# Silu on ScalarE itself, normalising moved to ScalarE, B and C parts in neighbouring partitions, and one PSUM bank less for C's row

### What is the reference?

```python
x_in, z = split(x @ W_in.T)                      # 512 columns each
u  = silu(causal_conv(x_in, 4 taps) + b_conv)
dt = softplus(u @ W_dt.T + b_dt); B = u @ W_B.T; C = u @ W_C.T    # 16 states
h  = exp(dt * A) * h + dt * B * u;  y = sum over states of h * C   # step by step over 4096 rows
x  = layernorm(x + (y * silu(z)) @ W_out.T)
p  = softmax(x @ router.T); the 6 best of 32 by p + bias; their p, normalised, are weights
x  = layernorm(x + sum of weight * expert(x) + shared_expert(x))
```

### Which lines change?

Both silus become one Silu of ScalarE, in place for u and out of PSUM for z; DVE's products, the scratch row of Z and the halving of weights go. The layer norm of the first block becomes x*rstd + shift on ScalarE, with the shift computed by a second GpSimd operation. `w_bc` gets a fourth copy of B and C, so that the second and third parts lie in neighbouring partitions (a copy that `sel` weighs with zero lies between): one subtraction and one cast over 64 partitions do what two of each did. C's row has one bank; PE writes the row of step s at the start of its step s, ahead of the transposes of step s-1. The freed bank `px_side` (number 2, tasks numbered from SIDE) takes LG, RK and GT, which move to other steps, one GT at a time. Six tables of steps change.

```diff
 PE_STEPS = {
-    0: [("RX", 0), ("RX", 1)], 1: [("IN", 0)], 2: [("IN", 1)], 3: [("IN", 2)], 4: [("IN", 3)],
-    5: [("LG", 1), ("Z", 0)], 6: [("Z", 1)], 7: [("Z", 2)], 8: [("Z", 3)],
-    9: [("RK", 0)], 10: [("GT", 0), ("GT", 1)], 11: [("GT", 2), ("GT", 3)],
-    12: [("BC", 0)], 14: [("DT", 0)], 16: [("DT", 1)], 18: [("DT", 2)], 20: [("DT", 3)],
+    0: [("RX", 0), ("RX", 1)], 1: [("IN", 0)], 2: [("IN", 1), ("LG", SIDE + 1)], 3: [("IN", 2)], 4: [("IN", 3)],
+    5: [("Z", 0)], 6: [("RK", SIDE), ("Z", 1)], 8: [("Z", 2)], 9: [("Z", 3)],
+    10: [("GT", SIDE)], 12: [("BC", 0), ("GT", SIDE + 1)], 14: [("DT", 0), ("GT", SIDE + 2)],
+    16: [("DT", 1), ("GT", SIDE + 3)], 18: [("DT", 2)], 20: [("DT", 3)],
     22: [("OUT", 1)], 24: [("OUT", 0)],
 ACT_STEPS = {
-    2: [("RX", 0), ("RX", 1)], 3: [("IN", 0)], 4: [("IN", 1)], 5: [("IN", 2)], 6: [("IN", 3)],
-    7: [("Z", 0)], 8: [("PROB", 0), ("Z", 1)], 9: [("Z", 2)], 10: [("Z", 3), ("TANH", 0)],
-    11: [("TANH", 1), ("TANH", 2)], 12: [("TANH", 3), ("GT", 0)], 13: [("GT", 1), ("GT", 2)], 14: [("GT", 3)],
-    15: [("BC", 0)], 17: [("DT", 0)], 18: [("ABS", 0)], 19: [("EXP", 0)], 20: [("DT", 1)], 21: [("ABS", 1)],
+    2: [("RX", 0), ("RX", 1)], 3: [("IN", 0)], 4: [("IN", 1)], 5: [("IN", 2), ("PROB", 0)], 6: [("IN", 3)],
+    8: [("Z", 0), ("Z", 1)], 10: [("SILU", 0), ("SILU", 1)], 11: [("Z", 2), ("Z", 3), ("SILU", 2), ("SILU", 3)],
+    12: [("GT", SIDE)], 14: [("GT", SIDE + 1)],
+    15: [("BC", 0)], 16: [("GT", SIDE + 2)], 17: [("DT", 0)], 18: [("ABS", 0), ("GT", SIDE + 3)], 19: [("EXP", 0)],
+    20: [("DT", 1)], 21: [("ABS", 1)],
-    26: [("EXP", 3), ("LN", 0)], 27: [("LN", 1), ("LN", 2)], 28: [("LN", 3)],
+    26: [("EXP", 3), ("LN", 0)], 27: [("LN", 1), ("LN", 2)], 28: [("LN", 3)], 30: [("NORM", 0)],
 VE_STEPS = {
-    7: [("LG", 1), ("CONV", 1)], 8: [("Z", 0), ("CONV", 2), ("CONV", 3)], 9: [("CHOOSE", 0), ("Z", 1)],
-    10: [("Z", 2)], 11: [("PLACE", 0), ("Z", 3)], 12: [("SILU", 0), ("SILU", 1)], 13: [("SILU", 2), ("SILU", 3)],
+    4: [("LG", SIDE + 1)], 6: [("CHOOSE", 0)], 7: [("CONV", 1)], 8: [("CONV", 2), ("CONV", 3)],
+    9: [("PLACE", SIDE)],
     16: [("BC", 0)], 17: [("GATE", 0)], 25: [("OUT", 1)], 27: [("OUT", 0), ("STATS", 0)],
-    28: [("SOFT", 0)], 29: [("SOFT", 1), ("SOFT", 2)], 30: [("SOFT", 3), ("NORM", 0)],
+    28: [("SOFT", 0)], 29: [("SOFT", 1), ("SOFT", 2)], 30: [("SOFT", 3)],
-SCATTERS = {12: 1, 13: 2, 14: 2, 15: 1, 16: 1, 17: 4, 18: 2, 19: 1, 20: 1, ...
+SCATTERS = {11: 1, 12: 1, 13: 1, 14: 1, 15: 1, 16: 1, 17: 2, 18: 2, 19: 1, 20: 1, 21: 1, ...
+            26: 1, 27: 1, 28: 3, 29: 1, 30: 1}
 LAST = {id(steps): last_steps(steps, more) for steps, more in (
-    (PE_STEPS, {14: [("OUT", 0)], 15: [("OUT", 1)], 20: [("RX", AGAIN), ("RX", AGAIN + 1)], 22: [("LG", AGAIN + 1)],
-                26: [("RK", AGAIN)]}),
-    (ACT_STEPS, {21: [("RX", AGAIN), ("RX", AGAIN + 1)], 24: [("PROB", AGAIN)]}),
-    (VE_STEPS, {16: [("OUT", 0)], 17: [("OUT", 1), ("STATS", 0)], 19: [("NORM", 0)], 23: [("LG", AGAIN + 1)],
-                25: [("CHOOSE", AGAIN)], 27: [("PLACE", AGAIN)]}),
+    (PE_STEPS, {18: [("OUT", 0)], 19: [("OUT", 1)], 23: [("RX", AGAIN), ("RX", AGAIN + 1)],
+                25: [("LG", SIDE + AGAIN + 1)], 28: [("RK", SIDE + AGAIN)]}),
+    (ACT_STEPS, {23: [("NORM", 0)], 25: [("RX", AGAIN), ("RX", AGAIN + 1)], 28: [("PROB", AGAIN)]}),
+    (VE_STEPS, {20: [("OUT", 0)], 21: [("OUT", 1), ("STATS", 0)], 27: [("LG", SIDE + AGAIN + 1)],
+                28: [("CHOOSE", AGAIN)], 30: [("PLACE", SIDE + AGAIN)]}),
...
+        if kind == "NORM":
+            act.wait_ge(self.rstd_done, q + 1)
+            if not (isinstance(q, int) and q < 2):
+                act.wait_ge(self.x1_stored, 16 * (q - 1) + FROM)
+                act.wait_ge(self.scattered[qpar], (q - qpar) * (8 * TS * TOPK) + 16)
+            for t in range(TS):
+                act.activation(self.x1[:, qpar, t, 0:D], self.xr[:, t, :], ACT.Identity, bias=self.shift[:, t:t + 1],
+                               scale=self.rstd[:, t:t + 1]).then_inc(self.x1_done, 1)
...
-            pool.tensor_tensor(self.rstd[:], self.var[:], self.half_c[:], ALU.pow).then_inc(self.rstd_done, 1)
+            pool.tensor_tensor(self.rstd[:], self.var[:], self.half_c[:], ALU.pow).then_inc(self.pow_done, 1)
+            pool.wait_ge(self.pow_done, q + 1)
+            pool.tensor_tensor(self.shift[:], self.minus[:], self.rstd[:], ALU.mult).then_inc(self.rstd_done, 1)
...
+            ve.tensor_scalar(self.minus[:], mv[:, :, 0], -1.0, None, ALU.mult)
...
-        cb_ps = ctx.enter_context(nc.psum_tensor("cb_ps", [P, 2, CH], F32))
+        cb_ps = ctx.enter_context(nc.psum_tensor("cb_ps", [P, CH], F32))
+        after.banks.append(ctx.enter_context(nc.psum_tensor("px_side", [P, CH], F32))[:])
...
-                wait(sp, tanh_z, TS * (q - 1))
+                wait(sp, zg_done, TS * (q - 1))
...
-                wait(pe, hc_done, SW * c + s - 1)
-                pe.matmul(cb_ps[:, s % 2, :], sel[:, NST + n:NST + n + 1].to_broadcast([3 * BC, P]), bc3[:, par, :],
+                wait(pe, hc_done, SW * c + s)
+                pe.matmul(cb_ps[:], sel[:, NST + n:NST + n + 1].to_broadcast([4 * BC, P]), bc3[:, par, :],
...
                 for s in range(SW):
+                    spread_c(c, s, par)
                     if s > 0:
                         sum_states(c, s - 1)
                     elif behind:
                         sum_states(c - 1, SW - 1)
-                    if s + 1 < SW:
-                        spread_c(c, s + 1, par)
-                    elif ahead:
-                        spread_c(c + 1, 0, 1 - par)
...
+                elif kind == "SILU":
                     act.wait_ge(conv_step, KI * (TAPS - 1) * q + KI * (TAPS - 2) + m + 1)
-                    act.activation(scr[:, m, :], u_sb[:, m, :], ACT.Tanh).then_inc(tanh_u, 1)
+                    act.activation(u_sb[:, m, :], u_sb[:, m, :], ACT.Silu).then_inc(u_done, 1)
                 elif kind == "BC":
+                    wait(act, dt_done, KI * q)
...
                 elif kind == "Z":
-                    if m > 0:
-                        act.wait_ge(px_free[1 - b], before + 1)
-                    act.activation(thz[:], px[:, b, :], ACT.Tanh).then_inc(tanh_z, 1)
+                    wait(act, g_done, 2 * TS * q)
+                    act.activation(zg[:, m, :], px[:, b, :], ACT.Silu).then_inc(px_free[b], 1)
+                    act.wait_ge(px_free[b], i + 1)
+                    act.sem_inc(zg_done, 1)
...
                     if ahead and s == SW - 1:
-                        if behind:
-                            pool.wait_ge(after.x1_done, TS * c)
                         times_u(c + 1, 1 - par, 0)
...
+                lo, lo2 = slice(2 * BC, 4 * BC), slice(3 * BC, 4 * BC)
                 ve.wait_ge(bc_hi, q + 1)
-                for r in (lo, lo2):
-                    last = ve.tensor_tensor(bcr[r], px[r, b, :], bc3[r, par, :], ALU.subtract)
-                last.then_inc(px_free[b], 1)
+                ve.tensor_tensor(bcr[lo], px[lo, b, :], bc3[lo, par, :], ALU.subtract).then_inc(px_free[b], 1)
                 ve.wait_ge(px_free[b], i + 1)
-                for r in (lo, lo2):
-                    last = ve.tensor_copy(bc3[r, par, :], bcr[r])
-                last.then_inc(bc_step, 1)
+                ve.tensor_copy(bc3[lo, par, :], bcr[lo]).then_inc(bc_step, 1)
```

More of the change, by code:

```diff
@@ L123, in bank @@
 def bank(use):
-    return (use[1] + (use[0] == "DT")) % 2
+    return 2 if use[1] >= SIDE else (use[1] + (use[0] == "DT")) % 2
 def tasks(steps, s, ahead, behind, late):
@@ L173, in transposes_of @@
     if u[0] == "OUT":
[L174 to L177, removed]
+        of = [("GT", KI - 2), ("GT", KI - 1)] if isinstance(c, str) else [("GT", SIDE + KI - 1)]
+    elif u[0] == "LG":
+        of = [("RX", u[1] % SIDE - 1 + v) for v in (0, 1)]
+    else:
+        return None
+    return [(bank(v), use_no(v, c, when)) for v in of]
 def wait(eng, sem, value):
@@ L251, in __init__ @@
         self.s_route = sem("routing_constants_landed")
-        self.px_full = [sem(f"px_full{i}") for i in range(2)]
-        self.px_free = [sem(f"px_free{i}") for i in range(2)]
+        self.px_full = [sem(f"px_full{i}") for i in range(3)]
+        self.px_free = [sem(f"px_free{i}") for i in range(3)]
         self.g_done = sem("g_done")
@@ L292, in tensor_use @@
         b = bank(u)
-        px = self.px
+        px = self.banks[b]
         if kind == "GT" and m == 0:
@@ L298, in tensor_use @@
         if kind in ("OUT", "LG"):
-            for v in (0, 1):
-                pe.wait_ge(self.px_free[v], before[v] + 1)
+            for v, use in before:
+                pe.wait_ge(self.px_free[v], use + 1)
         if kind == "RK":
@@ L329, in tensor_use @@
                 for n, (lhsT, rhs) in enumerate(terms):
-                    mm = pe.matmul(px[:, b, t * E:(t + 1) * E], lhsT[:], rhs, start=(n == 0 and t == 0),
```

(20 more changed lines are left out.)

89 lines of the change are left out of this document (36 added, 53 removed).

### Where does the old version spend its time?

The page is one execution under the profiler, slowest core; times in us unless marked ns, Lnnn a source line. Parts: engine busy times, 40 slices in busy tenths (PEclk is TensorE's granted clock), DMA queues, the critical chain, the costliest instruction groups (busy, mean ns, idle before and its releaser), DMA issues. The chain is left out here.

```text
span 1861.5 us, 25470 instructions
## 1 busy us (share of the span) xinstructions
PE 1328.4 (71%) x5905; PEld 915.7 (49%) x5906; DVE 1509.2 (81%) x2863; ACT 808.3 (43%) x1660; POOL 1161.5 (62%) x782
## 2 busy tenths in 40 slices
PE   4666767757667566676775856655789999999792
PEld 1334434534434444443452444444477777777551
DVE  3699999999999999999999998883355555555597
ACT  2736546535644644643653553321133333333232
POOL 0545645749748857865974974856455555555698
PEclk8768679679688778877867966756899999999996
DMA  6202002103202302301310320208955555555676
GB/s 217 79 16 70 29 17 69 40 23 109 79 12 92 109 1 76 107 29 42 122 47 11 112 77 4 81 24 311 285 168 160 167 162 170 160 167 162 239 255 209
DMA packets 114360, 200.48 MB, mean 108 GB/s; under 512 B 17378, under 2 KB 76516, under 8 KB 114276
## 3 DMA queue, kind: packets, MB, share of 16 engines
q1 hardware_dynamic: 93252, 133.41, 23.1%
q0 software_dynamic: 21024, 66.09, 9.9%
HBM read 124.73 MB, written 74.71 MB: 107 GB/s over the span
## 5 line engine op out<-in xcount | busy, mean ns | idle before, releaser
L849 POOL TENSOR_TENSOR dbu<-dtu,bb 128x1024 f32<-128x1024 f32 x256 | 603.6, 2359 | 331.9 <-DVE hc L950 320.9
L941 DVE TENSOR_TENSOR_SCAN h<-da_ps,carry,dbu 128x512 f32<-128x512 f32 x512 | 627.7, 1267 | 28.0 <-ACT da_ps L784 21.3
L685 PE MATMUL y_ps<-identity,hc 128*128 128x128 f32 x2048 | 362.7, 335 | 296.5 <-DVE hc L950 296.2
L685 PEld LDWEIGHTS y_ps<-identity,hc 128*128 128x128 f32 x2048 | 297.4, 173 | 463.1 <-DVE hc L950 416.7
L784 ACT ACTIVATE da_ps<-dt,a_neg 128x512 f32<-128x512 f32 x512 | 348.9, 682 | 279.0 <-DVE h L941 277.2
L1375 POOL DMA_INDIRECT results<-g,place x224 | 214.9, 959 | 203.4 <-issue 123.2
L950 DVE TENSOR_TENSOR hc<-h,cb_ps 128x1024 f32<-128x1024 f32 x256 | 307.6, 1202 | 1.2 <-DVE masks L489 0.6
L375 POOL DMA_INDIRECT expert_rows<-x,rows_at x192 | 193.1, 1006 | 83.8 <-issue 43.3
L1271 PE MATMUL ps<-wgu,gT 128*128 x896 | 233.6, 384 | 0.8 <-DVE gT L1490 0.8
L1490 DVE TENSOR_TENSOR gT<-xr,ps 128x128 f32<-128x128 f32 x224 | 64.4, 288 | 124.9 <-ACT xr L1333 122.6
L1271 PEld LDWEIGHTS ps<-wgu,gT 128*128 128x128 f32 x896 | 153.7, 192 | 13.9 <-issue 1.5
(11 more groups left out here) (157 smaller groups left out, 1791.6 us busy)
## 6 DMA issues: line engine op xcount, KB each, us to landing
xg<-expert_rows SPq DMA_DIRECT2D x224, 160.0 KB
bb<-b_rows SPq DMA_DIRECT2D x128, 256.0 KB, 3.3
wgu<-results SPq DMA_DIRECT2D x32, 768.0 KB, 4.4
wgu<-guT_d SPq DMA_DIRECT2D x8, 1024.0 KB, 13.2
expert_rows<-pads POOLq DMA_DIRECT2D x2, 2560.0 KB
xT<-xT_d SPq DMA_DIRECT2D x8, 512.0 KB, 3.7
xr<-x_d SPq DMA_DIRECT2D x8, 512.0 KB, 4.9
x_rows<-x SPq DMA_DIRECT2D x8, 512.0 KB
```

Source lines behind the costliest of these rows:

```text
L685: mm = pe.matmul(y_ps[:, t, m * P:(m + 1) * P], hc[:, s % 2, m, t * P:(t + 1) * P], ident[:], is_transpose=True, start=(s % NST == 0 and m ...
L849: pool.tensor_tensor(dbu[:, s % 2], dtu[:, MH * half:MH * (half + 1), :], bb[:, n, :].unsqueeze(1).to_broadcast([P, MH, CH]), ALU.mult).th ...
L941: ve.tensor_tensor_scan(h[:, s % HR, m, :], da_ps[:, m, :], dbu[:, s % 2, m, :], carry[:, n, m0 + m:m0 + m + 1], ALU.mult, ALU.add).then_i ...
```

### What were the times without the change?

| | |
|---|---|
| Median of 3 runs | 1861.81 us (1861.18 to 4665.98) |
| The profiled execution: its time, its span | 1863.7 us, 1861.5 us |
| Mean granted TensorE clock | 0.82 |
| Busy: PE, DVE, ACT, POOL | 1328.4, 1509.2, 808.3, 1161.5 us |
| Prologue, eight passes | to about 66 us, to about 1261 us |
| Seam, experts' tiles, sums and output | to about 1335, 1740, 1862 us |

### What was expected?

VectorE was taken to bound the kernel's scan stage. Gains of 74.6 us less costs of 17.3, 8.4 and 3.5 gave 45.4, from 1863.7 to 1818, and 1816 as the median of runs; range 1800 to 1842.

### What happened to the run time?

New time over old: 0.973, so faster.

The changed kernel takes 1812.47 us, the median of four runs (1811.11 to 1813.14); the kernel before takes 1863.49, the median of four runs measured for this. The ratio is 0.973, with a 95% interval of 0.9717 to 0.9744: 2.7% faster. The forecast was 1816, within 1800 to 1842, and faster. The total is 3.5 off; several of its terms are further off and make up for one another, which is what the rest is about. One execution of the kernel before (4665.98 us) and one of the fifth experiment (2263.24 us) fell in a slow state, which the medians include and all ratios leave out. The execution profiled after the change took 1811.1 us, with a span of 1809.3; the one before had a span of 1861.5, so the traces differ by 52.2.

A forecast was written before the change was run, and what follows sets the result against it.

The forecast's parts named there:

- What leaves VectorE (54.9): VectorE in the passes: silu products, normalising and paired subtractions and casts go, less the added negated mean; gain 54.9 us.
- Old waits (18.5): VectorE's earlier waits for late ScalarE decays, GpSimd at turns of passes, and last-pass logits go; gain 18.5 us.
- ScalarE's groups (17.3): Steps 8, 10 and 11: silu groups with table loads delay the decays, mostly at step 11; cost 17.3 us.
- the prediction's own last line: Prediction wrong if C-product or scan-for-ScalarE waits exceed their sums, or others wait for a non-VectorE engine in steps 12 to 16.
- The single C bank (8.4): PE spreads C in the step that uses it: late C at BC and LG behind IN, gates waiting; cost 8.4 us.
- GpSimd paced by its scatters (3): Steps 12 to 16: one scatter per step makes GpSimd's step 3.57 us, 0.09 over VectorE's; cost 3 us.
- The seam (0.5): Passage to the experts: normalising on GpSimd and ScalarE runs longer, but SP is the later side; cost 0.5 us.
- The prologue (1.2): Before the passes: first W_BC product starts about 2.4 us earlier, less an exp table reload of 1.28; gain 1.2 us.
- Longer groups: Rival: ScalarE's silu groups run longer, group three waiting for Z3's matmul, 3.3 us more per pass; 1840 us, chance 0.13.
- Another engine takes the gain back: Rival: GpSimd and PE pace steps 12 to 16, so the silu products' 18.9 us are lost; 1835 us, chance 0.11.
- Slower by the C row: Rival: PE at 1.2 GHz through BC and DT delivers C late in four steps per pass; 1894 us, chance 0.06.
- Everything hidden, at 1787: Rival: all added work is hidden beside listed VectorE work, leaving the full gain; 1787 us, chance 0.10.

The follow-up runs named there:

- the fifth experiment: Changed kernel with ScalarE's silu groups beside listed VectorE work, one scatter moved from step 29 to 10, last-pass Z silus at steps 6 and 9: 1786.27 us.
- the sixth experiment: Changed kernel with only the normalising put back on VectorE, GpSimd's dtu still not waiting for it: 1830.25 us, ratio 0.9821.
- the second experiment: Kernel before with only C's row put in a single PSUM bank, spread in the step that uses it: 1867.82 us against 1863.18, ratio 1.0026.
- the third experiment: Changed kernel with the three silu groups moved to steps 7, 8 and 9 beside listed VectorE work, Z's matmuls earlier on PE: 1795.46 us, ratio 0.9636.

### Why was the prediction right or wrong?

**What leaves VectorE (54.9).** The counts hold: busy time in the passes fell by 51.3, though two groups whose own work is as before grew by 6.7, so about 58 left. 64 partitions cost what 32 do: 694 and 424 ns above, beside 686 and 434 in the earlier trace rows; the lower bound was the right one. The step that failed is one that the prediction doesn't have: the soft-plus sums (4.8 in the passes) and, in the last pass alone, the product of the probabilities with the reciprocal of their sum, which moved there to step 28 (2.16 instead of 0.29, 1.9; at step 6 of the other passes it takes 0.29 as before), now start while dbu runs. Kernel after, timelines of VectorE and of GpSimd, step 28 of the last pass:

```profile
1182.26 2.16 DVE L462 TENSOR_TENSOR prob<-prob,rs 128x128 f32<-128x128 f32 x1
...
1181.90 2.35 POOL L854 TENSOR_TENSOR dbu<-dtu,bb 128x1024 f32<-128x1024 f32 x1
```

The prediction read from the rows which engine was free at a time and never which of two engines reading SBUF came first. The dropped wait of GpSimd belongs here too: the sixth experiment shows what it had kept apart.

**Old waits (18.5).** Without switches the scans wait 6.6 for ScalarE, against 21.3 in the earlier trace rows: 14.7 gone, where 12.0 were put on Z and on the last pass. At these places 12.1 went; most of the rest went at steps 4 and 16, which no term had. One reading was wrong: the longest of these waits, the 2.9 in the earlier trace rows, came behind a ScalarE that was waiting for PE, for Z's matmuls of 3.76 in the earlier trace rows, and not for VectorE. The 3.1 for the logits are gone. GpSimd's part fell by 3.9, and that this is the 4 of the forecast is chance. At the turns of the passes, where the 4 were put, it fell from 3.4 to 1.7; the other 2.2 went in steps 14, 15 and 19 of the last pass. From the third to the fourth and from the fifth to the sixth pass the scans still wait 0.69 and 0.68. Step 31 is 0.9 shorter over five turns, and longer at the sixth, that of the loop. GpSimd's dtu starts earlier without the wait, but now beside the last soft-plus sum, and takes 2.79 instead of 2.36; what else keeps the scans waiting there isn't shown. All old waits together: 21.7.

**ScalarE's groups (17.3).** The mechanism was right: the scans wait at step 12 of a middle pass, 2.35 by the timeline, and not near the other groups. The sizes: 27.1 - 6.6 = 20.5 of waits, and passes 20.7 longer than without the loads (steps 8, 10 and 11 are 22.4 longer, other steps 1.7 shorter). Kernel after, fifth pass, timelines of ScalarE and of VectorE:

```profile
683.23 1.28 ACT L781 ACT_TABLE_LOAD   x1
684.52 0.60 ACT L781 ACTIVATE zg<-px 128x512 f32<-128x512 f32 x1
685.36 0.60 ACT L781 ACTIVATE zg<-px 128x512 f32<-128x512 f32 x1 [0.24 <-ACT zg L781]
686.14 1.15 ACT L753 ACTIVATE u<-u 128x512 f32<-128x512 f32 x2 [0.18 <-ACT zg L781]
687.31 1.28 ACT L792 ACT_TABLE_LOAD   x1
688.60 0.69 ACT L792 ACTIVATE da_ps<-dt,a_neg 128x512 f32<-128x512 f32 x1
...
689.33 2.46 DVE L933 TENSOR_TENSOR_SCAN h<-da_ps,carry,dbu 128x512 f32<-128x512 f32 x2 [2.35 <-ACT da_ps L792]
```

The group takes 5.37, not 5.0: behind each silu of Z, ScalarE waits for its own write before it counts the row as done, 0.24 and 0.18. That is 0.4 in each of five passes. The rest is a miscount: rows are placed from the third pass on, so the second pass has no cover at step 10 either and pays 4.0 like the first, where 2.0 were put on it; and the last pass paid 3.0, not 1.6, of which 0.84 is a wait for Z's matmuls inside the group at step 8. By the prediction's own last line this step failed: the groups' waits exceed their sum. It also counted 42 loads and not 46, leaving out the last pass. By the Trainium skill (ScalarE: Activation LUTs, What ACT_TABLE_LOAD costs) a switch takes 2.66 us with its drain; the trace disagrees here too, with 1.28 for the load and the next decay 0.01 behind it. Normalising at nothing was right: the decays of step 31 wait for VectorE, not the other way.

**The single C bank (8.4).** Over-sized. In the changed kernel the product with C waits 1.7, of which 0.7 behind the last scan, and step 1, where the gate waits for transposes that now stand behind C, grew by 1.3 over all passes, step 17 by some 0.15 in four: about 3.5. The rows of the DT at 2.4 GHz were the right ones to lean on. The waits were forecast at BC and where LG follows IN. BC's showed, 0.33 in the second pass, and in full (3.0) where the bank was changed alone. LG's would show in step 4, and there the product with C waits for PE in no pass. The other two, 0.35 in the second pass and 0.31 in the last, stand behind matmuls of Z, for which the forecast had nothing.

**GpSimd paced by its scatters (3).** Wrong in sign. Steps 12 to 16 show no pacing. Four scatters in one step had put GpSimd behind in the kernel before, and steps 18 to 24 had been 3.48 to 3.59; they are 3.48 now, 2.2 less over five passes. The 3.57, which the prediction took from the earlier trace rows (their parts add up to 3.62), is the price only when GpSimd is already late. This is read from the steps' lengths; the scatters' new places were not tried by themselves.

**The seam (0.5).** From the end of the last gate to the first fetch of expert rows it was 72.9 and is 73.2, so the size is right, but SP is not the later side any more. Kernel after, timelines of GpSimd and of SP, beside the earlier trace rows:

```profile
1276.52 0.96 POOL L396 DMA_INDIRECT expert_rows<-x,rows_at  x1 [0.30 <-issue]
...
1278.18 0.71 SPq L1157 DMA_DIRECT2D tab_row<-tile_table  x1
1282.60 1.56 SPq L1174 DMA_DIRECT2D xg<-expert_rows  x3
```

The fetch comes 4.42 after the table is asked for, where it came 3.95 after in the trace of before, and the chain that ended last, on the page of the profile, names the scatters. **The prologue (1.2)** measured 1.85 between these two traces, but the first scan starts anywhere from 62.9 to 65.2 in the runs with the same prologue and loads, so the term isn't settled.

**The sum.** More left VectorE (3), more old waits went (3), C cost less (5), and GpSimd's pacing turned from 3 to -2 (5); against that stand the groups (3), the held-up sums (7) and the turn of the loop (1.6). With the prologue and what lies behind the passes that makes about 5 more than the forecast of 45.4, so about 51 where the traces give 52.2; a little over 1 is unassigned. Misses of 16 one way and 12 the other made a total only 3.5 off: the direction and the bounding engine were understood, the closeness is luck.

**The rivals.** Longer groups: by 0.4 in each middle pass, not by 3.3; the late matmul of Z that this rival names came once, in the last pass, for 0.84. Another engine takes the gain back: no, steps 12, 13 and 15 run at 3.48 in all passes. Slower by the C row: refuted, alone and in the change; the mechanism exists (0.50 of clock, 0.75 late; 3.31 late in the last pass of the second experiment) but in one step of a pass, not in four. Everything hidden, at 1787: not as delivered, but that is where the fifth experiment arrives, 1786, by placing alone.

### What carries over to other kernels?

A group of activations with a table of its own costs its length less the room in its step; look for steps in which the bounding engine has listed work and put the whole group there, before counting loads. Count into its length what it waits for: in the third experiment late matmuls made a group of about 4 one of 7.75. When an engine in the shadow gets more work, ask which of its instructions will now start just ahead of one on the bounding engine that reads two SBUF tiles: here moving one scatter took 4.9 us out of one step and 3.6 off the time. A wait that looks idle can be there to keep two engines apart; price it by what it prevents.

### What did the hardware show that was not expected?

- A VectorE sum of two SBUF tiles that starts during a GpSimd product stands still until that product ends (2.27 for two instead of 1.29), while an indirect DMA issued beside it costs it nothing (1.29).
- The same holds for one tensor-scalar operation of VectorE beside dtu: 3.39 for four, instead of 1.37, and dtu itself, which started 0.1 behind a soft-plus sum, took 2.78 instead of 2.36. It takes 2.81 in the kernel before, too, in the one pass where it starts beside that sum. So the one that comes second pays, on either engine.
- With the groups placed beside listed work, the scans of a kernel with 98 loads of 1.28 wait 7.1 for ScalarE, about as long as with 50 loads (6.6).
